# One embedding table in place of four, and the setup merged into the token stage

**Profiler page.** One profiled execution on the slowest core, in us unless ns is written; L12 is line 12 of the kernel. 1 busy time (PEld: TensorE's weight loads), 2 busy tenths in 40 slices (PEclk: granted clock), 3 DMA queues, 4 the chain that ended last, 5 costly groups with the idle time before them and its releaser, 6 DMA issues.

```text
span 1692.8 us, 33662 instructions
## 1 busy us (share of the span) xinstructions
PE 1563.5 (92%) x13184; PEld 1036.8 (61%) x13184; DVE 1227.3 (72%) x2891; ACT 902.3 (53%) x1778; POOL 1016.4 (60%) x562
## 2 busy tenths in 40 slices
PE   2589999999999999985799999999999999999997
PEld 2578888888888888764355555555555555555432
DVE  3467877778877877765788888778886888878830
ACT  2345555555554545532046666666665666656664
POOL 6744444544454400110348988888787887886986
PEclk9699999999999999986579999999998999989999
DMA  4313333233333322223818658476675575857443
GB/s 88 34 24 89 77 82 68 56 84 80 81 76 84 80 64 64 76 71 106 199 32 193 130 119 182 109 171 135 137 170 111 128 165 131 194 108 173 94 88 69
DMA packets 102668, 178.65 MB, mean 106 GB/s; under 512 B 29084, under 2 KB 63952, under 8 KB 91600
## 3 DMA queue, kind: packets, MB, share of 16 engines
q0 software_dynamic: 17712, 73.03, 23.7%
q1 hardware_dynamic: 83264, 102.66, 23.0%
q10 hardware_dynamic: 1536, 0.82, 0.3%
HBM read 66.37 MB, written 47.97 MB: 68 GB/s over the span
## 4 chain that ended last, share of the span: by engine, by line
PE 48%; DVE 3%; ACT 1%; DMA 0%; issue 0%; POOLq 0%; ACTq 0%; DVEq 0%
PE ab L1431 16%; PE ab L1377 14%; PE ab L1346 13%; DVE part_max L1580 2%; PE ab L1405 2%; PE ab L1389 2%; PE ab L1360 1%; ACT probs L1504 1%; DMA qs<-scr_lo 0%; PE ab L1353 0%; DVE res L1617 0%; POOLq L1221 0%; ACTq L1512 0%; DVE wide L1596 0%; DVE inv_rows L1602 0%
## 5 line engine op out<-in xcount | busy, mean ns | idle before, releaser
L1580 DVE TENSOR_REDUCE part_max<-ab 128x1 f32<-128x512 f32 x960 | 594.7, 682 | 133.0 <-PE ab L1346 131.1
L1504 ACT ACTIVATE probs<-ab 128x512 f32<-128x512 f32 x960 | 499.6, 602 | 292.2 <-PE ab L1431 288.2
L1554 POOL TENSOR_TENSOR prob_sum<-prob_sum,probs 128x2048 f32<-128x2048 f32 x118 | 549.4, 4656 | 54.0 <-ACT probs L1504 31.7
L1346 PE MATMUL ab<-ks,qs 96*128 96x512 f32 x960 | 406.3, 436 | 14.8 <-DMA qs<-scr_lo 12.7
L1431 PE MATMUL ab<-qs,ks 98*128 98x512 f32 x960 | 407.7, 431 | 5.0 <-ACT probs L1504 5.0
L128 POOL DMA_INDIRECT emb<-in_emb,idx_blk x256 | 250.7, 979 | 251.2 <-PE tb L446 151.4
L1431 PEld LDWEIGHTS ab<-qs,ks 98*128 98x128 f32 x960 | 182.9, 192 | 226.5 <-ACT probs L1504 119.2
L1377 PE MATMUL ab<-probs,vs 128*32 128x512 f32 x1920 | 259.1, 612 | 0.0
L1346 PEld LDWEIGHTS ab<-ks,qs 96*128 96x128 f32 x960 | 192.4, 201 | 76.1 <-DVE part_max L1580 30.3
L380 POOL TENSOR_SCALAR resid<-h,res_scale,shift 128x256 f32<-128x256 f32 x64 | 50.2, 795 | 215.9 <-DVE shift L876 215.9
L1554 POOL TENSOR_TENSOR prob_sum<-probs 128x2048 f32<-128x2048 f32 x15 | 68.6, 4576 | 70.7 <-ACT probs L1504 70.4
(11 more groups left out here) (183 smaller groups left out, 2567.4 us busy)
## 6 DMA issues: line engine op xcount, KB each, us to landing
probs<-probs POOLq DMA_DIRECT2D x59, 1024.0 KB, 7.1
ks<-scr_hi SPq DMA_DIRECT2D x70, 256.0 KB, 6.1
scr_hi<-hi SPq DMA_DIRECT2D x52, 256.0 KB, 3.4
scr_lo<-lo SPq DMA_DIRECT2D x52, 256.0 KB, 3.1
ks<-scr_lo SPq DMA_DIRECT2D x35, 256.0 KB, 6.4
vs<-scr_v SPq DMA_DIRECT2D x35, 256.0 KB, 7.7
scr_v<-v SPq DMA_DIRECT2D x16, 512.0 KB, 4.5
qs<-scr_hi SPq DMA_DIRECT2D x112, 64.0 KB, 7.4
```

Of the source, the lines that this page charges most:

```text
L1346: pe.matmul(max_bank[i % 3][:, :], qs[g % 3][0:ROWS, qt * P:qt * P + P], ks[slot[load_of[g][qt // QB]]][0:ROWS, j * 512:j * 512 + 512], st ...
L1504: act.activation(probs[:, kt % RING, j * 512:j * 512 + 512], score_bank[i % 3][:, :], ACT.Exp, scale=SCALE).then_inc(sem("unit_emptied"), 1)
L1554: pool.tensor_tensor(acc, other, probs[:, kt % RING, :], ALU.add)\
L1580: dve.tensor_reduce(part_max[:, r % 2, qt, j:j + 1], max_bank[i % 3][:, :], AX.X, ALU.max)\
```

**Timings so far.**

| | us |
|---|---|
| time, median of 3 runs (1684.85 to 1686.02) | 1685.83 |
| time of the profiled execution | 1694.56 |
| its span | 1692.8 |
| TensorE (PE) busy | 1563.5 (92%) |
| VectorE (DVE) busy | 1227.3 (72%) |
| ScalarE (ACT) busy | 902.3 (53%) |
| GpSimd (POOL) busy | 1016.4 (60%) |
| mean granted TensorE clock | 0.945 of full speed |

**Task.**

```python
# CUT = [0, 5000, 10000, 25000, 32000]; tables of widths 256, 64, 16, 4
out = zeros(tokens, 256)
for i in range(4):
    l, r = CUT[i], CUT[i + 1]
    mask = (flat >= l) & (flat < r)
    idx = clip(flat - l, 0, r - l - 1)
    e = einsum('nd,pd->np', embs[i][idx], projs[i])
    out = out + where(mask[:, None], e, 0)
h = out * sqrt(256)
# tokens lie in 0..127997: above 31999 no table holds them and h is 0
h = h + linear_attention(layernorm(h))     # Wq, Wk, Wv, Wo, feature maps
h = h + ffn_attention(layernorm(h))        # q_w, k_w, v_w, o_w: softmax attention
```

**Modification.** The host lays the four tables out as one of 32,002 rows and 340 columns: row 0 and row 32,001 are zeros, and each row between holds its own table's columns and zeros elsewhere. A token's row is its number clamped to -1..32000, plus one, so that a token outside of the tables gathers zeros. One gather per tile brings a whole row of 1,360 bytes, and the mask multiplications, the member masks and the copied index blocks are gone. The setup block is dissolved: its loads are issued in another order and counted by groups, and its splits and the combining of weights stand in the streams of the token stage. At the start, both halves of block 1's projection come ahead of block 0's features; before, they came between two of them. Some buffers of the setup are shared with others than before.

```diff
-        def gather(pool, par):
+        def gather(pool, f):
             for tile in range(TB):
-                for i in range(4):
-                    pool.indirect_dma_start(
-                        emb[:, par, tile, ECOL[i]:ECOL[i + 1]], None, tables[i],
-                        bass.IndirectOffsetOnAxis(ap=idx_blk[:, par, i, tile:tile + 1], axis=0),
-                    ).then_inc(sem(f"gathered{par}"), 16)
+                pool.indirect_dma_start(
+                    emb[:, f % 2, tile, :], None, a["emb"],
+                    bass.IndirectOffsetOnAxis(ap=index[:, TB * f + tile:TB * f + tile + 1], axis=0),
+                ).then_inc(sem(f"gathered{f % 2}"), 16)
...
+                sp.dma_start(tokens[:, :], a["tokens"]).then_inc(sem("tokens_loaded"), 16)
+                for dst, src in ((proj_t[:, 0:2, :], rows(a["proj_0_t"])), (proj_t[0:64, 2, :], a["proj_1_t"]),
+                                 (proj_t[64:80, 2, :], a["proj_2_t"]), (proj_t[80:84, 2, :], a["proj_3_t"])):
+                    sp.dma_start(dst, src).then_inc(sem("proj_loaded"), 16)
+                for dst, name in ((wq_rows, "Wq"), (wk_rows, "Wk")):
+                    sp.dma_start(dst[:, :, :], rows(a[name])).then_inc(sem("combined_loaded"), 16)
...
                 def embeddings(f):
-                    pe.wait_ge(sem("masked"), f + 1)
+                    if f == 0:
+                        pe.wait_ge(sem("const"), 3)
+                    pe.wait_ge(sem(f"gathered{f % 2}"), 16 * TB * (f // 2 + 1))
...
                 embeddings(0)
+                combine()
                 tokens_in(0)
                 embeddings(1)
                 first_normed(0)
-                for j in range(2):
-                    feature(0, j)
                 tokens_in(1)
-                for j in range(2, 4):
+                for j in range(4):
                     feature(0, j)
                 attn_values(0)
                 first_normed(1)
...
-                def mask_rows(f):
-                    dve.wait_ge(sem(f"gathered{f % 2}"), 256 * (f // 2 + 1))
-                    for i in range(4):
-                        out = emb[:, f % 2, :, ECOL[i]:ECOL[i + 1]]
-                        m = member[:, i, 4 * f:4 * f + 4].unsqueeze(2).broadcast_to([P, TB, DE[i]])
-                        ins = dve.tensor_tensor(out, out, m, ALU.mult)
-                    ins.then_inc(sem("masked"), 1)
-                    if f + 2 < BLOCKS:
-                        index_block(dve, f + 2, f % 2)
...
-                    if n + 3 < BLOCKS:
-                        mask_rows(n + 3)
...
-                mask_rows(0)
+                for fm in (fm_q, fm_k):
+                    dve.memset(fm[:, :, :], 0.0).then_inc(sem("zeroed"), 1)
+
+                dve.wait_ge(sem("tokens_loaded"), 16)
+                c.link(dve.tensor_scalar(clamped[:, :], tokens[:, :], -1.0, float(CUT[4]), ALU.max, ALU.min))
+                dve.tensor_scalar(index[:, :], clamped[:, :], 1.0, None, ALU.add).then_inc(sem("indexed"), 1)
+                c.link(dve.memset(state[:, :, :], 0.0))
+                split(["proj", "proj_tail"])
                 embeddings(0)
-                mask_rows(1)
+                split(["wq0", "wk0", "wq1", "wk1"])
                 tokens_in(0)
                 moments_out(False, True)
                 embeddings(1)
+                split(["wv", "fq", "fk", "fv"])
...
                 first_normed(0)
-                mask_rows(2)
...
                 tokens_in(1)
                 moments_out(False, True)
+                dve.wait_ge(sem("wo_scaled"), 1)
+                split(["wo"])
                 first_normed(1)
```

More of the change, by code:

```diff
@@ L19 @@
 CUT = [0, 5000, 10000, 25000, 32000]
-DE = [256, 64, 16, 4]
 ECOL = [0, 256, 320, 336, 340]
 TAIL = ECOL[4] - 256
+ROWS_OF_TABLE = CUT[4] + 2
 EPS = 1e-5
@@ L108, in token_stage @@
         nb = sb("nb", [P, KD])
-        index = sb("index", [P, 4, B * T // P], I32)
-        member = sb("member", [P, 4, B * T // P])
+        index = sb("index", [P, B * T // P], I32)
         s_proj = [sb(f"s_proj{i}", [P, 3, D], F32R) for i in range(2)]
@@ L116, in token_stage @@
         state = sb("state", [P, 4, P])
-        idx_blk = sb("idx_blk", [P, 2, 4, TB], I32)
         emb = sb("emb", [P, 2, TB, ECOL[4]])
-        tables = [a[f"emb_{i}"] for i in range(4)]
-        def index_block(dve, f, par):
-            dve.tensor_copy(idx_blk[:, par, :, :], index[:, :, 4 * f:4 * f + 4]).then_inc(sem("indexed"), 1)
-        def gather(pool, par):
+        def gather(pool, f):
             for tile in range(TB):
-                for i in range(4):
-                    pool.indirect_dma_start(
-                        emb[:, par, tile, ECOL[i]:ECOL[i + 1]], None, tables[i],
-                        bass.IndirectOffsetOnAxis(ap=idx_blk[:, par, i, tile:tile + 1], axis=0),
-                    ).then_inc(sem(f"gathered{par}"), 16)
+                pool.indirect_dma_start(
+                    emb[:, f % 2, tile, :], None, a["emb"],
+                    bass.IndirectOffsetOnAxis(ap=index[:, TB * f + tile:TB * f + tile + 1], axis=0),
+                ).then_inc(sem(f"gathered{f % 2}"), 16)
         with ExitStack() as setup:
@@ L138, in token_stage @@
             tokens = tmp("tokens", [P, B * T // P], I32)
-            lower = tmp("lower", [P, 4, B * T // P])
-            above = tmp("above", [P, 4, B * T // P])
+            clamped = tmp("clamped", [P, B * T // P])
             proj_t = tmp("proj_t", [P, 3, D])
@@ L152, in token_stage @@
             fv_t = tmp("fv_t", [P, KD, D])
[L153 to L229, removed]
-                    for i in range(4):
[L231 to L247, removed]
-                    dve.tensor_scalar(wo_s[:, :, :], wo_t[:, :, :], rms_col[:, 0:1], QSCALE,
-                                      ALU.mult, ALU.mult).then_inc(sem("wo_scaled"), 1)
-                    dve.wait_ge(sem("wo_scaled"), 1)
-                    for n, (dst, src) in enumerate(loaded_splits + combined_splits):
-                        dve.wait_ge(sem("rounded"), n + 1)
-                        dve.tensor_tensor(dst[1], src, dst[0].bitcast(F32), ALU.subtract)
-                @block.tensor
-                def _(pe):
-                    pe.wait_ge(sem("fm_loaded"), 8 * 16)
-                    pe.wait_ge(sem("loaded"), LOADS * 16)
-                    for k in range(KD):
-                        for j in range(KD):
-                            pe.matmul(bank[2 * k][:, j * P:j * P + P], wq_rows[:, j, k * P:k * P + P],
-                                      fm_q[:, :, :].rearrange("p a b -> p (a b)"), start=True, stop=True)
-                            last = pe.matmul(bank[2 * k + 1][:, j * P:j * P + P],
-                                             wk_rows[:, j, k * P:k * P + P],
-                                             fm_k[:, :, :].rearrange("p a b -> p (a b)"),
-                                             start=True, stop=True)
-                        last.then_inc(sem("feat_w"), 1)
@@ new lines, in token_stage @@
+        hi = sb("hi", [P, 4, NB], F32R)
+        lo = sb("lo", [P, 4, NB], F32R)
+        xn_t = [sb(f"xn_t{i}", [P, KD, NB], F32R) for i in range(2)]
+        combined = [four[:, i, 0:D] for i in range(4)]
+        splits = {"proj": ([x[:, 0:2, :] for x in s_proj], proj_t[:, 0:2, :]),
+                  "proj_tail": ([x[0:TAIL, 2, :] for x in s_proj], proj_t[0:TAIL, 2, :])}
+        for k in range(KD):
+            for i, (name, dst) in enumerate((("wq", s_wq), ("wk", s_wk))):
+                splits[f"{name}{k}"] = ([x[:, k, :] for x in dst], combined[2 * k + i])
@@ L272, in token_stage, with is_split @@
+        for name, dst, src in (("wv", s_wv, wv_t), ("fq", s_fq, fq_t), ("fk", s_fk, fk_t), ("fv", s_fv, fv_t),
+                               ("wo", s_wo, wo_s)):
+            splits[name] = ([x[:, :, :] for x in dst], src[:, :, :])
+        def is_split(name):
+            return sem("split"), list(splits).index(name) + 1
         emb_t = [sb(f"emb_t{i}", [P, 3, NB], F32R) for i in range(2)]
@@ L302, in token_stage @@
         xn_f = sb("xn_f", [P, KD, NB])
-        xn_t = [sb(f"xn_t{i}", [P, KD, NB], F32R) for i in range(2)]
         newton = sb("newton", [P, TB * H])
-        hi = sb("hi", [P, 4, NB], F32R)
-        lo = sb("lo", [P, 4, NB], F32R)
         v2 = sb("v2", [P, H, TB, DH])
@@ L357, in token_stage @@
         first_order += [("emb_t", 1, k) for k in range(3)] + [("x1_t", 0, k) for k in range(KD)]
-        first_order += [("feature", 0, j) for j in range(2)] + [("h", 1, half) for half in range(2)]
-        first_order += [("feature", 0, j) for j in range(2, 4)] + [("v", 0, half) for half in range(2)]
+        first_order += [("h", 1, half) for half in range(2)]
+        first_order += [("feature", 0, j) for j in range(4)] + [("v", 0, half) for half in range(2)]
         first_order += [("x1_t", 1, k) for k in range(KD)]
@@ L376, in residual @@
                     pool.wait_ge(sem("x2_stats"), n + 1)
+                    if n == 0:
```

(121 more changed lines are left out.)

**Forecast.** TensorE was taken to bound the token stage once it flows; 32 us of start waits, a few us from block 2's gather and 0 to 3 us later, less exposed latency, summed to 34 us: 1651 us, range 1641 to 1661.

**After the run.** The edit saved 1.3% of the run time.

The changed kernel takes 1662.14 us (median of 4 runs, 1660.69 to 1665.5) against 1685.34 us before: 23.2 us less, a ratio of 0.9866 with a 95% interval of 0.985 to 0.9882. The prediction was 1651 us with a range of 1641 to 1661.

The account below looks back on a forecast made before the run.

Parts of the forecast that it names:

- One source for the waits: Start of the token stage: TensorE's 17.7 us setup-load wait and 21.9 us embeddings wait both come from sixteen gathers per block.
- The wait of block 1 goes: Token stage start: block 1 lands near 16.5 us while block 0 is still being projected, removing the 13.7 us wait.
- Block 0 lands near 11.5 us and starts 18 us earlier: Token stage start: four gathers end near 8.5 us, land near 11.5 us, and block 0 starts about 18 us earlier.
- The 3 us themselves: Block 0's gather: the time from issue to landing, put at about 3 us.
- Gains reach the end in full: From token stage to kernel end: the 32 us are all in series with the end, everything behind being a TensorE queue.
- the forecast's sum of 34: Whole kernel: the predicted total saving, 34 us, giving 1651 us.
- Masks and gathers of later blocks are off the path, 0 to 3 us: Later blocks: masks and gathers leave VectorE and GpSimd, off the path, for a gain of 0 to 3 us.
- The exposed latency behind the projection and a low granted clock: First block: projection-to-first-normalised-tile latency is exposed again and a low clock may be met; losses given no size.
- The way to be slower: Attention stage: granted clock falls from 0.95 to 0.91, adding 38 us, about 1690 us; chance of slower 0.02.

**Why the direction was right and the size was not.**

**The main cause.** The gain of 23.2 us is that GpSimd issues four gathers per block instead of sixteen, at about 1.25 us each, while the pipeline fills. With four gathers per tile put back into the changed kernel and all else left, the time was 1682.76 us instead of 1662.14: 20.6 of the 23.2 us are gone. The one table alone, in the old structure, gave 11.5 us (1673.82 us), since block 0 then waited for the setup until 25.05 us. Gathers and setup are two chains that run side by side to the same point. Merging the setup (with the masks dropped and the new order of the first two blocks) without thinning the gathers was worth 2.5 us, thinning them without merging 11.5, both 23.2. The masks and the new order were not taken back by themselves.

**One source for the waits: half right.** The forecast named TensorE's wait of 17.7 us for the last setup load and its 21.9 us for masked embeddings, and put both down to the gathers. With the one table alone the wait for embeddings went, and TensorE still stood 18.8 us for the last setup load. That wait is the setup's own.

**The wait of block 1 goes: right.** Before, TensorE stood 13.7 us for block 1's masked embeddings. After, its transposes begin at 25.89 us instead of 52.28, with no wait for the gather.

**Block 0 lands near 11.5 us and starts 18 us earlier: this step failed.** The forecast had block 0's four gathers issued by about 8.5 us and landed 3 us later. They were issued by 8.61 us, but into DMA engines that the weight loads kept full (busy share 1.03 to 1.19 from 8 to 14 us), and landed 7.3 us later, at 15.92. Block 0 started 13.7 us earlier (29.60 to 15.92 us), not 18. With the later weight loads held until block 0 had landed, it landed at 11.76 us, the first turn began at 50.24 us instead of 57.05, and the time was 1657.27 us instead of 1662.14. So the mechanism was right and one term, the landing, was mis-sized: the forecast put the loads in order of need and did not ask whether the gather shared their DMA engines. Of the 10.8 us that were missing from the forecast (34 less 23.2), 6.6 were missing when the first turn began (84.44 to 57.05 us, 27.4 earlier).

The 3 us themselves were read in the kernel before, from the end of the last issue (24.83 us) to the first mask multiplication (27.76 us), when few loads were left (DMA busy share 0.17 from 24 to 26 us, 0.02 from 26 to 28). The trace puts the end of that gap down to the change from the setup block to the token stage, and not to the gather. That it comes near the 3.2 us of the run with the loads held is in part luck.

**Gains reach the end in full: this failed too, by less.** The forecast took everything behind the start as one queue that only shifts. From the first turn to the last masked scores the changed kernel took 681 us instead of 678, with TensorE 2.9 us longer busy on the same work at a mean granted clock of 0.97 instead of 0.98. The way from there to the softmax attention took 1.2 us less, so that this stage began 25.65 us earlier (814.67 to 789.02). With the loads held the first turn began 34.2 us earlier than in the kernel before (50.24 against 84.44 us), which meets the forecast's sum of 34, and the time still fell by 28.0 us only. All five changed kernels had 681 to 685 us from the first turn to the last masked scores, at 0.97. What holds the clock a little lower there was not isolated, and there is one trace of each. The last 2.4 us between 25.65 and the timed 23.2 stay open too. The interval of the timed gain is 19.9 to 25.3 us. The profiled execution of the kernel before (1694.56 us) was about 9 us above its timed median, and its softmax attention took 878 us, against 875 in the changed kernel and 870 in the four other changed kernels, so one trace cannot place them.

**Masks and gathers of later blocks are off the path, 0 to 3 us: right at the low end.** VectorE lost 27 us of work in the turns and GpSimd 163 us, 147 of them gathers, and the turns did not get shorter.

**The exposed latency behind the projection and a low granted clock were set against the gain without a price.** TensorE waits 6.3 us for block 0's normalised tiles, 2.1 us more than the 4.2 before. The low clock came too (0.66 on average from 30 to 40 us), but the kernel before had 0.64 and 0.50 from 40 to 50 and from 50 to 60 us, so no new loss shows. Taking the combining of weights off the way to the projection won nothing: with it behind the projection (and the loads held) the first turn began at 54.77 us, against 50.24 with it ahead. The projection then took 7.2 us instead of 4.4, its matmuls 0.39 to 0.40 us on average instead of 0.28 to 0.29, and the combining came on top behind it.

**The way to be slower did not come.** The forecast's way was that the softmax attention's mean granted clock falls from 0.95 to 0.91. It was 0.96.

**What to carry to other kernels.**

At the start of a pipeline, count the instructions of the engine that issues the gathers, and not only their bytes: here fewer, wider gathers shortened the fill, while in steady state the same saving (147 us of GpSimd's gathers) was worth nothing. When a transfer moves to an earlier time, price its landing by what else is on the DMA engines at that time, and hold back loads that nobody needs yet. Two chains that meet have to be shortened together: here each alone gave at most half of what both gave.

**What the runs showed of the hardware that was not expected.**

- A gather of 128 rows of 1,360 bytes keeps GpSimd busy for 0.96 us on average, gathers of 16 to 1,024 bytes per row for 0.98 us; with the gap of 0.30 us between two, one leaves about every 1.25 us either way.
- Four such gathers landed 3.2 us after the end of the last issue with the DMA engines 0.61 to 0.68 busy, and 7.3 us after it beside 256 KB weight loads that filled them.
- TensorE's first work is slow though the clock column prints 1.00 there. The twelve transposes of block 0, its first work, took 2.79 us in the changed kernel, with 1.00 printed from 16 to 18 us, and the same twelve of block 1 took 1.49 us, close to the ratio of the two clock levels (1.2 and 2.4 GHz). At the start of a run the column should be checked against the durations.
- GpSimd's scaling of the residual (64 instructions on 128x256 elements, the same code in both) took 0.80 us on average, at most 1.84, in the kernel before, and 0.56, at most 0.78, in the kernel after. With sixteen gathers per block put back it stayed at 0.57 us, so the gathers did not slow it. VectorE's mask multiplications are the likely cause, as all kernels without them are alike in this; no run brought them back alone.
